# A recommendation network on one core: layer 2 in two column blocks, pair moves in longer runs, a ring of six gather groups and new instruction orders

### Which function is being tuned?

```python
# B = 1024 rows, 13 dense inputs, 26 tables of 12500 x 128
x = numerical_input
for w, b in bot_params:                       # 13 -> 512 -> 256 -> 128
    x = relu(x @ w.T + b)
bottom = x
emb = vmap(lambda tbl, idx: tbl[idx])(emb_tables, categorical_inputs.T)
concat = concatenate([bottom[:, None, :], transpose(emb, (1, 0, 2))], axis=1)   # 27 x 128 per row
inter = einsum('bnd,bmd->bnm', concat, concat)
y = concatenate([bottom, inter[:, tril(27, -1)], pad], axis=1)                  # 128 + 351 + 1
for w, b in top_params[:-1]:                  # 480 -> 1024 -> 1024 -> 512 -> 256
    y = relu(y @ w.T + b)
return y @ w.T + b                            # 256 -> 1
```

### Which lines change?

Layer 2 (512 columns) becomes two blocks of 256 columns, so a tile has seven blocks in place of six, which take the two `acc` and `flipped` buffers in turn through all tiles. `pairs` and `dots_j` are laid out by halves, so that one move has runs of 3 x 64 floats (768 B) in place of 64 floats (256 B); `dots_j` keeps one half instead of two, so its writers wait for the transfers of the half before. The ring of gathered groups has six places instead of five. The plans of the three engines are new: thirteen bottom blocks, instead of five, precede the first turn. A path by which TensorE stages weights (`VIA`) is added with a count of zero, so no step of it runs; a cast copy of the identity is added once. The same products, in the same precision, are computed.

```diff
-RING = 5
+RING = 6
-BLOCKS = [(0, 0), (0, 1), (1, 0), (1, 1), (2, 0), (3, 0)]
+VIA = 0
+BLOCKS = [(0, 0, 512), (0, 512, 512), (1, 0, 512), (1, 512, 512), (2, 0, 256), (2, 256, 256), (3, 0, 256)]
...
-        order += [(t, 4, p) for p in range(4)]
+        order += [(t, 4, 0), (t, 5, 0), (t, 4, 1), (t, 5, 1), (t, 6, 0)]
         order += [(t + 1, 0, 0)] if t + 1 < TILES else []
-        order += [(t, 5, 0), (t, 5, 1)]
+        order += [(t, 6, 1)]
         order += [(t + 1, 1, 0)] if t + 1 < TILES else []
...
+LOW_OF_PIECE = {(2, 0): 0, (3, 0): 0, (2, 2): 1, (4, 0): 2, (5, 0): 2, (4, 1): 3, (6, 0): 4, (6, 1): 5}
...
 PE_PLAN = """
-    bbbbbTTbbbbbTbbbbbbTTbbbbbTbdbTbTdbbbTTbmmmTfmmmfmTTmmmmfmTTdfTmmmmdTfTmmmTfymTmdfmTmmmfmmTmTmfT
-    mmfmTmmTdfmTTmmdmfmyTfmmfmTTmmmTmmmfdfmmmmTTfmTTmmdmfmyTTfmmmTmfTmmmmmfdfmmmmTfTmTmmTTfmymfdmfm
-    TmTmmTmmfmdTfmmmmTTfmTTmmTmfmydfTmmfmTmmmmmmfdTfmmmmTTfmTTmmdmfmyTTfmmmfmmmmmTmfdfmmmmfmmmmfmyfm
-    mfmmmmmmfmmfmmmfmmfy
+    bbbbbbbbbbbbbTbbTbbbTbbTbTbTbbdbTbbTbTdbTmmmTfmTmmmfdTmTmTmmTfmmfdTTmmmfTTfmmmdmmfTTyfmmfmmmTmmmT
+    TmfdfmmmmfTTfmmTmTfmymmfTdmmmfmTmmmfmTmfdmmmfTTfmmTTmTfmymmfTTdTfmmmmmmmmfdTTfmTmmmfTfmmmTTfmmyT
+    mfdmmTfmTTmmmdfTmmmfmTmmfTTfmmTmdfmmyTmfdfmmTmmmmmfTmmfmTmTTfmmfTmmdmmfTTfymmfmmmmmmfmdfmmmmffmm
+    mfmmyfmmfmmmmmmfmmfmmmffmmfy
 """
...
-        pairs = sb("pairs", [P, 3, 2, P], F32)
-        dots_j = sb("dots_j", [SMALL, SMALL, P], F32)
+        pairs = sb("pairs", [P, 2, 2, 3, HALF], F32)
+        dots_j = sb("dots_j", [SMALL, SMALL, HALF], F32)
...
+        def low_weights(last):
+            piece = last // STAGED
+            return piece + 1 if piece // 2 < VIA else piece // 2 * 2 + 2
+        def bank(t, i):
+            return (NW * t + i) % 2
...
-                    sp.dma_start(pairs[at:at + small_rows(r), :, d, b], dots_j[0:small_rows(r), j:j + 3, b]
+                    sp.dma_start(pairs[at:at + small_rows(r), d, h].rearrange("p c b -> p (c b)"),
+                                 dots_j[0:small_rows(r), j:j + 3].rearrange("p j b -> p (j b)")
                                  ).then_inc(pairs_in[h], 16)
...
             def piece(t, i, p):
-                n, m = BLOCKS[i]
...
+                n, m, cols = BLOCKS[i]
+                if p == 0 and NW * t + i >= 2:
+                    pe.wait_ge(wide_copied, NW * t + i - 1)
...
+                elif (i, p) in LOW_OF_PIECE:
+                    pe.wait_ge(lo_done, HID * t + LOW_OF_PIECE[i, p] + 1)
...
-                        last = nc.tensor.matmul(acc[:, i % 2, 0:WIDE[n]], h[:, k, part, :], w[:, at:at + WIDE[n]],
+                        last = nc.tensor.matmul(acc[:, bank(t, i), 0:cols], h[:, k, part, :], w[:, at:at + cols],
...
             def flip(t, i):
...
-                for c in range(WIDE[BLOCKS[i][0]] // P):
-                    last = nc.tensor.transpose(flipped[:, i % 2, c * P:(c + 1) * P],
-                                               wide[:, i % 2, c * P:(c + 1) * P], ident[:])
+                for c in range(BLOCKS[i][2] // P):
+                    last = nc.tensor.transpose(flipped[:, bank(t, i), c * P:(c + 1) * P],
+                                               wide[:, bank(t, i), c * P:(c + 1) * P], ident[:])
...
         def copy_dots(engine_wait, engine_copy, t, h, step, quadrants, small_done, big_done):
...
-                if t > 0:
-                    engine_wait(pairs_in[h], 16 * MOVES * t)
+                if h == 1:
+                    engine_wait(pairs_in[0], 16 * MOVES * (t + 1))
+                elif t > 0:
+                    engine_wait(pairs_in[1], 16 * MOVES * t)
...
-                    nc.scalar.copy(xs[:, 1:4, 0, :], pairs[:, :, t % 2, :]).then_inc(x_hi, 1)
+                    nc.scalar.copy(xs[:, 1:4, 0, :].rearrange("p c (h b) -> p c h b", h=2),
+                                   pairs[:, t % 2].rearrange("p h c b -> p c h b")).then_inc(x_hi, 1)
```

More of the change, by code:

```diff
@@ L77 @@
 BOT_ORDER = bottom_order()
-BLOCKS = [(0, 0), (0, 1), (1, 0), (1, 1), (2, 0), (3, 0)]
+VIA = 0
+STAGED = 512
+BLOCKS = [(0, 0, 512), (0, 512, 512), (1, 0, 512), (1, 512, 512), (2, 0, 256), (2, 256, 256), (3, 0, 256)]
 NW = len(BLOCKS)
 HID = NW - 1
-WIDE = [min(512, o) for o in TOP]
-BLOCK_PIECES = {0: [(0, 1), (1, 4)], 1: [(0, 1), (1, 4)], 2: [(0, 2), (2, 4), (4, 6), (6, 8)],
-                3: [(0, 2), (2, 4), (4, 6), (6, 8)], 4: [(0, 2), (2, 4), (4, 6), (6, 8)], 5: [(0, 2), (2, 4)]}
+BLOCK_PIECES = [[(0, 1), (1, 4)], [(0, 1), (1, 4)], [(0, 2), (2, 4), (4, 6), (6, 8)],
+                [(0, 2), (2, 4), (4, 6), (6, 8)], [(0, 4), (4, 8)], [(0, 4), (4, 8)], [(0, 2), (2, 4)]]
 def piece_order():
@@ L110 @@
 PE_PLAN = """
-    bbbbbTTbbbbbTbbbbbbTTbbbbbTbdbTbTdbbbTTbmmmTfmmmfmTTmmmmfmTTdfTmmmmdTfTmmmTfymTmdfmTmmmfmmTmTmfT
-    mmfmTmmTdfmTTmmdmfmyTfmmfmTTmmmTmmmfdfmmmmTTfmTTmmdmfmyTTfmmmTmfTmmmmmfdfmmmmTfTmTmmTTmfmymfdmfm
-    TmTmmTmmfmdTfmmmmTTfmTTmmTmfmydfTmmfmTmmmmmmfdTfmmmmTTfmTTmmdmfmyTTfmmmfmmmmmTmfdfmmmmfmmmmfmyfm
-    mfmmmmmmfmmfmmmfmmfy
+    bbbbbbbbbbbbbTbbTbbbTbbTbTbTbbdTbbTbTdbTmmmTfmTmmmfdTmTmTmmTfmmfdTTmmmfTTfmmmdmmfTTyfmmfmmmTmmmT
+    TmfdfmmmmfTTfmmTmTfmymmfTdmmmfmTmmmfmTmfdmmmfTTfmmTTmTfmymmfTTdTfmmmmmmmmfdTTfmTmmmfTfmmmTTfmmyT
+    mfdmmTfmTTmmmdfTmmmfmTmmfTTfmmTmdfmmyTmfdfmmTmmmmmfTmmfmTmTTfmmfTmmdmmfTTfymmfmmmmmmfmdfmmmmffmm
+    mfmmyfmmfmmmmmmfmmfmmmffmmfy
 """
 ACT_PLAN = """
-    rrrhvrrhrbbsrhrvrrhvreevreehereeerhsvbbhHshHvHveHveeebeHeeevbRsyveHeeesbHvHvHveHeevebseReeeybHsH
-    vvHeHeeebsvHveReeeybvHsHvHeHeeebsHvvRysHeeHeevbvHeHeeebsvHvvRyeHeeesbHvHeHeeebsvHveReeeyvHsHvHeH
-    eeesHRyHHHHHRy
+    rrrrhrrbbsrrvhrrvrhvreeerebvhreeeevbshHsvhHeeevebhvHHehveeebsHvHeeeeRbvyHsHvHeHeeebsHvHvRysHveee
+    ebHHvHeeeebHsvHvRysHveHveeebHevHeeebsHvHvRysHeeeevHbveHeeebHsvHvHeReeeyvbsHeHeeebsHvHvHHveeeeRvH
+    ysHHeHeeesHHRyHHHHHHRy
 """
 DVE_PLAN = """
-    rrhvllrhlrrvlhrslrrlvrhlrlrhleveereeeerelvrshhlclvolclhslovlhlcocveeoeeceeovecevsceeoecvesocvoco
-    vceeoveecseeeecvocsovccoeeoeescvovceeeecvocsvoccoeeoeescvovcvccsoeeeoevcocevoeeescvovccevoeceeso
-    ccoevoeeescvovceeeecvocsoccoeeoeescoccocococococ
+    rrhlrrlrshrlvrrlrvhrlvrlreveeerhllveeeerhlslcvholcsloevhelvcleeochloevleeechclovosceeecevocsovcv
+    coeeoeecscovocvccsoeeeeovcocoeeececovsovcvccsoveeoeeccoeveoveecscoocvcvcsoeeeeovcevoeceeosccovov
+    ceeeeccsoeeoeevscocovcvococeeecveocsococeeoeecscooccococococcooc
 """
@@ L150, in build @@
         ident = sb("ident", [P, P], F32)
+        ident_r = sb("ident_r", [P, P], F32R)
         vec = sb("vec", [P, sum(VECS)], F32)
@@ L187, in build @@
         w_hi_dve = sem("w_hi_dve")
+        w_staged = sem("w_staged")
         w_lo_done = sem("w_lo_done")
@@ L191, in build @@
         ident_done = sem("ident_done")
+        ident_r_done = sem("ident_r_done")
         idx_steps = sem("idx_steps")
@@ L237, in bottom_out, with weights_whole @@
             return hb1[:, m, :] if n == 1 else bottom[:, h * BOT_N:(h + 1) * BOT_N]
+        def low_weights(last):
+            piece = last // STAGED
+            return piece + 1 if piece // 2 < VIA else piece // 2 * 2 + 2
+        def weights_whole(n):
+            return (w_hi_act if n % 2 else w_hi_dve), n // 2 + 1
+        def bank(t, i):
+            return (NW * t + i) % 2
         def layer_in(n):
@@ L270, in move_pairs @@
             def move_pairs(t, h):
-                d, b = t % 2, slice(HALF * h, HALF * (h + 1))
+                d = t % 2
                 sp.wait_ge(small_act, 2 * t + h + 1)
@@ L276, in move_pairs @@
                     j = small_first(r) - 1
-                    sp.dma_start(pairs[at:at + small_rows(r), :, d, b], dots_j[0:small_rows(r), j:j + 3, b]
+                    sp.dma_start(pairs[at:at + small_rows(r), d, h].rearrange("p c b -> p (c b)"),
+                                 dots_j[0:small_rows(r), j:j + 3].rearrange("p j b -> p (j b)")
                                  ).then_inc(pairs_in[h], 16)
-                sp.dma_start(pairs[31:32, 0:2, d, b], dots_j[0:1, 0:2, b]).then_inc(pairs_in[h], 16)
-                sp.dma_start(pairs[63:64, 1, d, b], dots_j[1:2, 1, b]).then_inc(pairs_in[h], 16)
+                sp.dma_start(pairs[31:32, d, h, 0:2].rearrange("p c b -> p (c b)"),
+                             dots_j[0:1, 0:2].rearrange("p j b -> p (j b)")).then_inc(pairs_in[h], 16)
+                sp.dma_start(pairs[63:64, d, h, 1], dots_j[1:2, 1]).then_inc(pairs_in[h], 16)
             for t, h in HALVES:
@@ L359, in dot, with stage_weights @@
                 last.then_inc(dots_done, 1)
-            def piece(t, i, p):
-                n, m = BLOCKS[i]
-                if i < 2 and p == 0:
-                    pe.wait_ge(x_lo, 2 * t + 1)
-                    if t > 0:
[L366 to L372, removed]
-                    pe.wait_ge(wide_copied, NW * t + i - 1)
-                    pe.wait_ge(lo_done, HID * t + (1, 1, 3, 5)[i - 2])
-                if i in (2, 4) and p == 2:
-                    pe.wait_ge(lo_done, HID * t + i)
+            def stage_weights(k):
```

(80 more changed lines are left out.)

16 lines of the change are left out of this document (6 added, 10 removed).

### What does the profiler show before the change?

One profiled execution on the slowest core, in us unless ns is written; L12 is line 12 of the kernel. 1 busy time (PEld: TensorE's weight loads), 2 busy tenths in 40 slices (PEclk: granted clock), 3 DMA queues, 4 the chain that ended last, 5 costly groups with the idle time before them and its releaser, 6 DMA issues.

```text
span 471.6 us, 8343 instructions
## 1 busy us (share of the span) xinstructions
PE 354.3 (75%) x3440; PEld 277.7 (59%) x3440; DVE 179.7 (38%) x342; ACT 128.5 (27%) x303; POOL 207.6 (44%) x216
## 2 busy tenths in 40 slices
PE   5689749965849946696828959468781998997995
PEld 3356427844637735584617847356661786785774
DVE  3444427933505314332504244142430544533221
ACT  1231325213413204321504133032330433422111
POOL 6776652874562554245271714717366245000000
PEclk9765758995977987798976979859795798998999
DMA  7991110121120121112120201202112112000000
GB/s 254 391 372 50 42 42 16 40 46 34 38 55 18 36 43 37 27 30 45 19 54 8 57 20 24 53 20 46 30 41 50 21 28 45 11 1 3 1 0 0
DMA packets 14617, 25.33 MB, mean 54 GB/s; under 512 B 7131, under 2 KB 8539, under 8 KB 14581
## 3 DMA queue, kind: packets, MB, share of 16 engines
q0 software_dynamic: 6656, 13.64, 13.1%
q1 hardware_dynamic: 7924, 11.17, 6.9%
HBM read 24.31 MB, written 0.00 MB: 52 GB/s over the span
## 4 chain that ended last, share of the span: by engine, by line
PE 60%; issue 19%; another core or an unknown queue 6%; SPq 4%; DVE 4%; DMA 3%; POOL 1%; ACT 1%; ACTq 0%; DVEq 0%
PE acc L383 33%; PE dots L356 9%; PE acc L331 8%; PE turned L342 5%; PE flipped L399 5%; SPq L277 3%; DMA pairs<-dots_j 2%; DVE wide L599 1%; POOL gathered L306 1%; DMA gathered<-tables,rows_of 1%; DVE dots_j L437 1%; SPq L279 1%; DVE s_h L607 1%; ACT xs L505 1%
## 5 line engine op out<-in xcount | busy, mean ns | idle before, releaser
L306 POOL DMA_INDIRECT gathered<-tables,rows_of x208 | 206.2, 991 | 192.2 <-PE turned L342 131.9
L383 PE MATMUL acc<-w_hi,s_h 128*128 128x512 f32 (+1 forms) x448 | 147.3, 395 | 3.3 <-DVE s_h L607 2.2
L356 PE MATMUL dots<-vT 128*27 128x26 f32 x2048 | 46.9, 210 | 78.3 <-issue 78.0
L383 PEld LDWEIGHTS acc<-w_hi,s_h 128*128 128x128 f32 x448 | 85.9, 196 | 22.4 <-issue 6.4
L356 PEld LDWEIGHTS dots<-vT 128*27 128x27 f32 x2048 | 34.8, 125 | 92.1 <-issue 91.6
L383 PE MATMUL acc<-w_lo,s_h 128*128 128x512 f32 (+1 forms) x224 | 86.2, 385 | 0.0
L383 PE MATMUL acc<-w_hi,xs 128*128 128x512 f32 x128 | 52.4, 454 | 1.9 <-issue 1.0
L383 PEld LDWEIGHTS acc<-w_lo,s_h 128*128 128x128 f32 x224 | 44.0, 196 | 6.5
L511 ACT ACTIVATE s_h<-flipped 128x512 fp32r<-128x512 f32 x40 | 24.0, 600 | 87.5 <-PE flipped L399 74.7
L399 PE MATMUL flipped<-ident,wide 128*128 128x128 f32 x176 | 33.0, 312 | 18.2 <-DVE wide L599 14.9
L437 DVE COPY dots_j<-dots 14x224 f32<-14x224 f32 x32 | 17.4, 543 | 76.8 <-PE dots L356 76.4
(11 more groups left out here) (37 smaller groups left out, 214.4 us busy)
## 6 DMA issues: line engine op xcount, KB each, us to landing
w_raw<-w SPq DMA_DIRECT2D x17, 512.0 KB
gathered<-tables,rows_of POOLq DMA_INDIRECT x208
bias<-biases SPq DMA_DIRECT2D x1, 896.0 KB
bw_sb<-bw SPq DMA_DIRECT2D x1, 512.0 KB
pairs<-dots_j SPq DMA_DIRECT2D x16, 10.5 KB
pairs<-dots_j SPq DMA_DIRECT2D x16, 8.2 KB
pairs<-dots_j SPq DMA_DIRECT2D x16, 6.0 KB
pairs<-dots_j SPq DMA_DIRECT2D x16, 3.8 KB
```

What stands on the lines that cost most here:

```text
L306: nc.gpsimd.indirect_dma_start(gathered[:, max(TURNS) * (G % RING) + e, :], None, tables, bass.IndirectOffsetOnAxis(ap=rows_of[:, c:c + 1] ...
L356: last = nc.tensor.matmul(dots[32 * q:32 * q + SLOT, h, a * TABLES:(a + 1) * TABLES], vT[:, s, :], vT[:, s, 1:SLOT], start=True, stop=True ...
L383: last = nc.tensor.matmul(acc[:, i % 2, 0:WIDE[n]], h[:, k, part, :], w[:, at:at + WIDE[n]], start=(k == 0 and f == 0), stop=(k == KCH[n] ...
```

### How fast was the old version?

| what | value |
| --- | --- |
| time, median of 3 runs | 475.17 us (475.04 to 476.56) |
| the profiled execution, its own time | 473.44 us |
| its span | 471.6 us |
| PE busy (TensorE products) | 354.3 us, 75% of the span, 3440 products |
| DVE busy (VectorE) | 179.7 us, 38% |
| ACT busy (ScalarE) | 128.5 us, 27% |
| POOL busy (GpSimd, gathers) | 207.6 us, 44% |
| mean granted TensorE clock | 0.836 |

### What did the forecast say?

TensorE, working in its plan's order, was taken to bound the kernel. 475.2 - 7 (flips) - 2 (first turns) - 1.5 (end) + 2 (staging buffer) gave about 467 us, range 457 to 477 us.

### Faster or slower?

Change in run time: +0.91%.

The changed kernel takes 475.16 us (median of 40 runs, 471.9 to 483.05), the kernel before 472.99 us in the same series (median of 40 runs, 467.44 to 480.48). The ratio is 1.0091, with a 95% interval of 1.0069 to 1.0113: slower by 0.9%, where 467 us, faster by 1.7%, had been forecast, counted from the 475.2 us of three runs. (The ratios here leave disturbed runs out; the medians of all runs differ by 0.5%.) The profiled execution of the changed kernel happened to be one of its longest (482.16 us); so a second trace of it, whose execution took 478.64 us, stands beside it in all that follows.

A forecast was written before the change was run, and what follows sets the result against it.

The forecast's parts named there:

- two products of 256 columns cost as much as one of 512: TensorE, layer 2: splitting it into two halves, 192 added products, was to add about 0 us.
- The step that failed: Flips waiting 14.9 us, in 8 places, for VectorE's copy of a block: half was to go, 7 us.
- a forecast gain of 8.5: Whole kernel: 7 us from flips, 2 from first turns, 1.5 at the end, less 2 for the staging buffer.
- the first turns would no longer wait 4.7 us for gathers: Prelude: with thirteen bottom blocks ahead of the first turns, 2 us of their 4.7 us wait for gathers taken off.
- 1.5 of the 2.9 us between the last product of layer 2 and the first of layer 3 at the end: End of the run: half the gap before layer 3 starts was to be covered, 1.5 us.
- the way to a slower time: Small products' issue waits grow 4.4 of 78.0 us, staging waits stop VectorE, flips keep waiting: about 480 us; slower, chance 0.21.
- For the halved staging buffer 2 us were given back: Halved staging buffer: added waits between the halves' copies were to cost 2 us.

### Why the prediction failed

The main cause of the measured outcome: the change gains where no gathers are issued and loses at least as much where they are. With all but the first five or six of the 64 groups of gathers left out, the change takes the kernel from 349.6 to 342.9 us; with all gathers it is 0.9% slower. In the traces two sums grow with the change, and only when gathers run. The first is stops, stretches over 2 us in which TensorE, VectorE and ScalarE all stand still while GpSimd issues gathers or has just issued them: 4.2 us before, 25.1 and 17.0 us in two traces of the changed kernel. The second is the busy time of TensorE's products of the top layers: 218.5 us before, 224.9 and 226.7 us after. With few gathers there are no such stops, and these products take 210.0 us before and 208.5 us after.

The two sums account for the difference between the traces. With few gathers the span falls by 18.7 us (346.8 to 328.1); with all gathers it grows by 5.2 us in the second trace (471.6 to 476.8). Of these 23.9 us the stops make up 12.8 (17.0 less 4.2) and the top products 9.6 (grown by 8.2 instead of shrunk by 1.4). Less stops and top products, 249.0 us of the span are left before, and 230.4 and 233.1 us in the two traces of the changed kernel, 228.6 and 232.5 us in two variants of it with five places in the ring all along or at first; a variant with the old orders up to the first top product is the exception, with 245.1 us. This is an account of single executions: the trace with few gathers is of the fastest of four runs, and by the medians the gain there is 6.6 us and not 18.7.

By stretches, the changed kernel's traces lose 2.2 and 1.0 us up to the first small product of tile 1, lose 11.0 and 8.6 us from there to the last small product of tile 7, and gain 4.5 and 4.4 us in the rest, in which no gather is issued.

Point by point:

- That two products of 256 columns cost as much as one of 512 was right: from start to start 0.118 and 0.230 us, in stretches with gathers as without. Yet about one in eight of the top products' steps in the changed kernel, 6% before and under 4% with few gathers, takes nearly twice that (0.213 and 0.427 us). Four in five of these slow steps of the changed kernel lie where the granted clock is 0.5, the lower level of 1.2 GHz. The mean granted clock over the span is the same (0.836 before, 0.839 and 0.837 after), so it is more of the top products that fall into the slow stretches, as behind the stop that ends at 264.2 us: from 261 to 281 us the granted clock is 0.50.
- The step that failed: that half of the 14.9 us in which flips (the transposes of finished blocks) wait for VectorE's copy would go, 7 us of a forecast gain of 8.5. It read the wait as one of order, which a second block and a new order can cover, and had no term for answers of TensorE that come late. With few gathers it was right: all waits of flips fell from 15.3 to 5.6 us, more than the 7 us forecast. With all gathers they rose from 18.1 to 24.1 and 20.2 us, since VectorE itself was waiting: in one stop of the second trace TensorE's signals came 10.0 and 8.3 us after the recorded ends of the products. A sign of it stood in the trace of before: ahead of one such copy VectorE idled 10.04 us, which ended with no instruction that had just finished, and TensorE's flip behind it waited 5.0 of the 14.9 us. The prediction did not ask what had ended that wait.
- That the first turns would no longer wait 4.7 us for gathers was right (2 us of it were counted, since something else might end the prelude), and worth nothing: a wait of 9.7 us for a bottom block came in its place in one trace, waits of 6.9 us in the other, and tile 0's small products were done at 81 and 79 us instead of 71.
- That 1.5 of the 2.9 us between the last product of layer 2 and the first of layer 3 at the end would be covered was right: 1.2 us are left. Other waits went there too, so that from the last small products on 48.4 us became 43.9 and 44.0. The two rows of the changed kernel:

```profile
473.04 0.28 PE L411 MATMUL acc<-w_hi,s_h 128*128 128x256 f32 x1
...
474.56 0.36 PE L411 MATMUL acc<-w_hi,s_h 128*128 128x256 f32 x1 [0.29 <-DVE s_h L650]
```

- That the waits inside the small products would grow with 192 more products, the way to a slower time, did not happen: 78.0 us before, 69.7 and 73.0 after.
- For the halved staging buffer 2 us were given back. No such wait shows in the traces: no copy of a half tile's small products is held up behind the moves of the half before. The kernel before with the 768 B runs and the halved buffer alone gave a ratio of 1.004 (0.998 to 1.010), which settles nothing.
- That the measured 475.16 us lies inside the range of 457 to 477 us is luck: the forecast was counted from 475.2 us, the median of three runs, while 40 runs of the kernel before gave 472.99 us, and the time moved the other way.

What stays open: which part brings the stops. In the old orders two blocks alone cost nothing that can be measured (ratio 0.999, 0.995 to 1.003), and the new layout with the ring of six costs 0.8% (1.008, 1.004 to 1.013); but taking the sixth group from the changed kernel left it at 1.010 (1.003 to 1.017). More stops go with the new orders (17 to 25 us with the whole of them, 4 to 13 with the old), but no run isolates the orders, and stops vary from one execution to the next. Nor is it shown what holds TensorE's answers.

### What carries over to other kernels?

A wait whose releaser had itself been idle, with no instruction that had just ended to release it, is not shown to be a wait of order: look at what else runs in that stretch before counting it as gain. Here TensorE's signals came some 10 us after the recorded ends of its products, beside gathers. Where gathers run through most of a kernel, try a change also with the gathers left out; the two times tell a gain that isn't there from one that is there and eaten. And a stretch without the disturbance, here the last 48 us, shows the change's own effect in an ordinary trace.

### What did the runs show of the hardware?

- In the nine traces with all gathers, a set of 128 small products takes 2.9 to 17.5 us when gathers are issued during it, and mostly 1.27 us (at most 2.2) when none is; in the trace of before the 12 sets that met gathers took 115 us. Once held up, they advance in jumps of about 0.7 us or a multiple of it, with one to six products at a time. The Trainium skill, page "SBUF — State Buffer", section "Who interferes with whom", says in its rules on the ports of the SBUF that TensorE and ScalarE never wait on anyone. These traces show TensorE held up all the same, by whatever path: a plan that reads that sentence as holding for every wait misses some 95 us here (the sets take 121.6 us in before, 26.0 with few gathers).
- TensorE's signals can be late beside gathers. In the trace of before, two signals came 0.13 us apart, at 276.26 and 276.39 us, though 12 products of 512 columns, which take 2.7 us, lie between the products that they tell of (recorded as done at 269.33 and 272.08 us). In the second trace of the changed kernel two came at 304.45 and 304.58 us, for products recorded as done at 294.47 and 296.23 us.
- Some stops ended 2.3 to 3.0 us after the last gather of a train had been issued: 29.87 to 32.90 and 261.32 to 264.19 us in the first trace of the changed kernel, 302.19 to 304.48 us in the second, 273.81 to 276.28 us in before. Others ended while a gather was still being issued, as the one that ended at 305.96 us in the first trace. The Trainium skill, page "Perfetto Trace Analysis", section "Summary: the profiler window per engine type", says that the recorded end of a DMA whose descriptors GpSimd makes, as these gathers are, is the end of descriptor generation, with the data movement hidden, and that TensorE's end is an estimate. By the recorded ends alone a late signal can't be told from a product that ended late; the pairs of signals above tell them apart.
- Taking the later gathers away saved 124 us of 473.8 in the kernel before, though the waits of TensorE in its trace put only 4.7 us down to gathered rows.
